# Moving the feed-forward of each token tile from two tiles behind attention to one tile behind it, in a two-layer transformer block kernel

## The chip, the cores and the metric

The kernel runs on 8 cores of one Trainium2 chip, one batch element to a core (the first four cores are one die, the others the second). The metric is the device time of the slowest core in microseconds: 458.95 as the median of 3 runs (458.87 to 460.09). The engines are named TensorE (PE in the profile, PEld its weight loads), VectorE (DVE), ScalarE (ACT) and GpSimd (POOL); SyncE (SP) issues all DMAs from one queue.

## The reference

The output is two mixing blocks, one after the other:

```
xn = layernorm(x)
x  = x + ssm(xn) + windowed_transformer(xn)      # block one
xn = layernorm(x)
x  = x + linear_attention(xn) + router_ffn(xn)   # block two
```

`ssm` is a state-space scan over 512 tokens with 16 states for each of 512 channels. `windowed_transformer` has two layers, each of them:

```
h = shift_token(x)                     # the second half of the features comes from the token before
q, k, v = heads(h @ wqkv)              # l2 norm, rotation, 8 heads of 64
x = x + local_attention(q, k, v) @ wo  # window of 128 tokens and the 128 before it
h = layernorm(shift_token(x))
a, g = split(h @ w1 + b1)              # 682 hidden features each
x = x + (a * gelu(g)) @ w2 + b2
```

A core has 512 tokens of width 256, that is 4 tiles of 128 tokens, in float32.

## The kernel before

Block one is `stage_one`, block two is `stage_two`. The order of every engine's instructions is written out by hand. The two layers of four tiles make eight tiles, `ATT`, with g from 0 to 7; below, tile g is ATT[g]. Every engine has a function or loop body `attention` for one tile, and they run these one after the other.

**PSUM.** Four banks are shared by all products of the transformer. `block_products` lists the products in order with the engine that empties each; `Banks.claim` lets TensorE write a product only when the one four places ahead of it in the list has been emptied. The order of the list and the order of each engine's program must agree. Two more banks hold rows of the scan's output matrix (`Crow`), two hold decays.

**What TensorE does in tile g:** for a tile of layer one (the second layer) to come, the turned input (`features`); the scores of tile g; the projection q of tile g+1; half of the turned probabilities (`turn_p`); projection v; the other half; projection k; then the gate products of the feed-forward of tile g-2 (`ffn_hidden`, 48 matmuls into three banks, each with two gate and two value pieces); one scan row (`ssm_row`); the turned inverse sums (`turn_sums`, bank `rb`); the product of the probabilities with v (`attend`, bank `oT`); the closing product of the feed-forward of tile g-2 (`ffn_down`); the turned q and k of tile g+1; the turned normed rows of tile g-1 (`ffn_in`, bank `nT`); and the output product `wo`.

**What the other engines do for it.** ScalarE takes the exponentials, copies banks to SBUF, widens the row sums (`widen_sums`), takes `oT`, computes the gates (`ffn_gates`, six GELUs, with a load of the GELU table ahead and of the exponential table behind), scales and shifts the turned rows (`ffn_features`), and writes the decays of the scan. VectorE takes maxima, rotates q and k, does the statistics (`norm_starts`) and the scaling (`norm_ends`) of the second layer norm, multiplies values by gates (`hidden`), adds the products to the residual `xf` (`add_rows`), and runs the scans and weighs the states. GpSimd finishes q and k (`scale_qk`), makes the scan's inputs and adds its outputs (`rows`); it works in the order of its own program. POINTS places the 32 half rows of the scan: four in each tile from tile 1 on (A to D), one ahead, three behind the last tile.

**The shifted rows.** When `wo` of tile g has been added to `xf`, SyncE copies the rows of `xf` into `xs`, one token later for the second half of the features (lines 527 to 530), in three DMAs: one for the first half, one for rows 1 to 127 and one for row 0, which comes from the last row of the tile before. `norm_starts` waits for the three. Only after them does SyncE come to the loads of tile g+1. Behind the last tile it issues the loads `values_gates` and then, in line 537, fetches x again into `xs` for tiles 2 and 3 (`x_again[1]` and `x_again[2]`); GpSimd adds these to `xf` in `add_x`.

**Behind the last tile** (the tail) stand the feed-forward of tile 6, that is (1, 2), then that of tile 7, three more half rows of the scan, the gating of the scan's output on GpSimd (`gates`), and `ssm_out`, which multiplies it by the output weights. `ssm_out` needs `gated_ready` from GpSimd for its first half and `last_gated` from VectorE for its second; VectorE's `last_states` itself waits for GpSimd's `rest_gated`. Block two begins when `ssm_out` has been added to `xf`.

```
def rows_free(sp, point):            # SyncE, after the shifted rows of each tile
    j = HALF_AT.get(point)
    if j is not None and j % 2 and (j + 7) // 2 < NS:
        load_row(sp, (j + 7) // 2)
```

## Time and profile before

| | |
|---|---|
| median of 3 runs | 458.95 us (458.87 to 460.09) |
| the profiled execution | 460.5 us |
| its span, slowest core (core 3) | 458.7 us |
| spans of the eight cores | 450.8 to 458.7 us |
| TensorE busy | 410.5 us, 90% |
| VectorE busy | 302.2 us, 66% |
| ScalarE busy | 259.6 us, 57% |
| GpSimd busy | 243.8 us, 53% |
| granted TensorE clock, core 3 | 0.974 |

The span is that of the first to the last instruction of the slowest core; 1.8 us of the execution lie around it. The profile shows all engines beside each other. A window of it tells for one stretch how long each engine was busy in it; the timeline gives the instructions of one engine in order, runs of like ones merged, with the idle time ahead of them and what released them in square brackets. The granted clock is 1.00 where TensorE runs at 2.4 GHz and 0.50 where it runs at 1.2 GHz. Within the span, tiles 1 to 7 take from 71.7 to 256.35 us, the tail from there to 284.8 us, and block two the rest.

### The profile page before, as it was taken

Reading aid. Unit: us, or ns where it says so; the run is one execution under the profiler, and the core shown is the slowest. Engines: PE = TensorE matmul, PEld = TensorE weight load, DVE = VectorE, ACT = ScalarE, POOL = GpSimd, SP = SyncE. Lnnn points to the kernel's source line nnn. Section 1 sums busy time; section 2 is a strip of 40 time slices with the busy share of each in tenths; the row PEclk is TensorE's granted clock in tenths of the full one; section 3 lists DMA queues with packets and bytes.
Section 4 is the critical chain, followed back from the end, with each engine's and each line's share of the span. In section 5 each row is a group of like instructions: output and inputs, shape, how many; then the busy total and the mean of one; then the engine's idle time right before and its main releaser. Section 6 shows DMA issues by size and latency. Waiting matters only on the chain.

```text
span 458.7 us, 6553 instructions; the slowest of 8 cores (450.8 to 458.7 us)
## 1 busy us (share of the span) xinstructions
PE 410.5 (90%) x2334; PEld 273.2 (60%) x2334; DVE 302.2 (66%) x509; ACT 259.6 (57%) x592; POOL 243.8 (53%) x140
## 2 busy tenths in 40 slices
PE   1699969579999889999996969998999999999997
PEld 1344426266858576776875867445454445877785
DVE  4392568889899999989969897720678105633321
ACT  2358666548777785868757657434387452352122
POOL 0094038297798999879798965126312004312420
PEclk9999799889999999999997989999999999999999
DMA  6878712001014101103238253000000000000000
GB/s 144 211 171 220 219 45 81 23 7 53 3 34 150 35 25 34 25 8 83 12 125 279 88 175 94 1 0 1 0 1 1 0 0 1 0 1 13 13 1 23
DMA packets 29350, 27.53 MB, mean 60 GB/s; under 512 B 14359, under 2 KB 24166, under 8 KB 29318
## 3 DMA queue, kind: packets, MB, share of 16 engines
q1 hardware_dynamic: 29318, 27.11, 20.5%
q8 instruction: 19, 0.31, 0.3%
q14 instruction: 13, 0.11, 0.1%
HBM read 25.50 MB, written 0.56 MB: 57 GB/s over the span
## 4 chain that ended last, share of the span: by engine, by line
PE 71%; DVE 13%; ACT 5%; DMA 4%; issue 3%; POOL 2%; SPq 1%; DVEq 0%; ACTq 0%; POOLq 0%
PE ps L1699 35%; PE ps L545 30%; DVE one_st L1144 4%; DMA one_xs<-one_xf 3%; PE ps L554 3%; PE ps L664 1%; DVE one_scratch L1066 1%; DMA one_xs<-in_L_attn_x 1%; DVE one_qk L1066 1%; DVE one_ssq L1207 1%; PE ps L1707 1%; ACT one_dt L799 1%; DVE one_xs L1081 1%; DVE one_nmax L1222 1%; ACT one_sm L799 1%
## 5 line engine op out<-in xcount | busy, mean ns | idle before, releaser
L1395 POOL TENSOR_TENSOR one_st<-one_brow,one_xa 128x1024 f32<-128x1024 f32 x32 | 75.4, 2362 | 6.1 <-DMA one_brow<-rows_b 2.1
L1144 DVE TENSOR_TENSOR_SCAN one_st<-ps,one_st 128x512 f32<-128x512 f32 x64 | 74.4, 1205 | 0.0
L1410 POOL TENSOR_TENSOR one_y<-one_y,one_st 128x1024 f32<-128x1024 f32 x29 | 68.5, 2362 | 5.2 <-DVE one_st L1066 5.2
L545 PE MATMUL ps<-one_wqkv,one_hT 128*128 128x512 f32 x96 | 47.7, 624 | 2.3 <-ACT one_sm L799 2.3
L545 PEld LDWEIGHTS ps<-one_hid,one_w 128*128 128x128 f32 (+1 forms) x384 | 44.7, 185 | 4.6 <-issue 2.2
L545 PE MATMUL ps<-one_hid,one_w 128*128 128x128 f32 (+1 forms) x384 | 46.6, 281 | 0.9 <-ACT one_hid L799 0.9
L799 ACT ACTIVATE ps<-one_dt 128x512 f32<-128x512 f32 x64 | 36.5, 603 | 3.9 <-DVE one_st L1144 3.9
L1380 POOL TENSOR_TENSOR one_qk<-one_qk,one_scratch 128x1024 f32<-128x1024 f32 x8 | 18.9, 2358 | 36.5 <-DVE one_scratch L1066 36.5
L799 ACT ACTIVATE one_sm<-ps,one_nmax 128x256 f32<-128x256 f32 (+1 forms) x64 | 27.7, 456 | 15.6 <-DVE one_nmax L1222 15.6
L181 ACT ACT_TABLE_LOAD x26 | 33.4, 1283 | 5.3 <-PE ps L1699 3.9
L1066 DVE TENSOR_TENSOR one_st<-one_st,ps 128x1024 f32<-128x1024 f32 x29 | 35.1, 1210 | 0.2
L2142 POOL TENSOR_TENSOR two_vt<-two_v,two_decay_k 128x1024 f32<-128x1024 f32 x3 | 6.6, 2205 | 47.1 <-PE ps L1699 29.8
L2142 POOL TENSOR_TENSOR two_ogg<-two_og,two_gate 128x512 f32<-128x512 f32 x8 | 10.2, 1277 | 39.5 <-DVE two_og L1986 39.5
L545 PEld LDWEIGHTS ps<-one_wqkv,one_hT 128*128 128x128 f32 x96 | 17.8, 199 | 17.8 <-issue 14.1
L545 PE MATMUL ps<-one_w,one_hid 128*128 128x256 f32 (+2 forms) x96 | 25.2, 405 | 0.5 <-DVE one_hid L1306 0.5
L664 PEld LDWEIGHTS ps<-one_ident,one_sm 128*128 128x128 f32 x112 | 12.5, 141 | 18.4 <-DVE one_scratch L1066 12.8
L664 PE MATMUL ps<-one_ident,one_sm 128*128 128x128 f32 x112 | 15.8, 278 | 8.0 <-DVE one_scratch L1066 7.0
L1222 DVE TENSOR_REDUCE one_nmax<-ps 128x2 f32<-128x512 f32 (+1 forms) x32 | 18.4, 618 | 5.5 <-PE ps L545 5.3
L545 PEld LDWEIGHTS ps<-one_w,one_hid 128*128 128x128 f32 (+2 forms) x96 | 17.5, 196 | 6.5 <-issue 3.7
L1385 POOL TENSOR_TENSOR one_qk<-one_qk,one_rnorm 128x1024 f32<-128x1024 f32 x8 | 15.2, 1902 | 10.5 <-ACT one_rnorm L799 10.3
L545 PE MATMUL ps<-one_hid,one_vv 128*64 128x128 f32 x224 | 15.7, 297 | 4.9 <-DVE one_hid L1306 4.9
L545 PEld LDWEIGHTS ps<-one_kT,one_qT 64*128 64x128 f32 x224 | 14.6, 197 | 6.3 <-issue 6.3
(220 smaller groups left out, 876.1 us busy)
## 6 DMA issues: line engine op xcount, KB each, us to landing
one_brow<-rows_b SPq DMA_DIRECT2D x16, 256.0 KB, 3.5
one_wqkv<-in_L_ffn_wqkv SPq DMA_DIRECT2D x2, 1536.0 KB, 9.3
one_w<-in_L_ffn_w SPq DMA_DIRECT2D x2, 1364.0 KB
one_w<-in_L_ffn_w SPq DMA_DIRECT2D x2, 640.0 KB
one_in_w<-in_L_attn_in_w SPq DMA_DIRECT2D x1, 1024.0 KB, 7.7
one_wo<-in_L_ffn_wo SPq DMA_DIRECT2D x2, 512.0 KB, 9.3
two_wq<-in_L_attn_Wq SPq DMA_DIRECT2D x1, 1024.0 KB, 6.7
two_w1t<-in_W_turned SPq DMA_DIRECT2D x1, 1024.0 KB, 15.3
```

The lines of the kernel that those rows point to most:

```text
L181: self.nc.scalar.preload_act_table_set(self.now)
L545: return pe.matmul(out, lhsT, rhs, start=first, stop=last)
L664: last = pe.transpose(bank[:, h, k, :], sm[:, p, h, k * P:(k + 1) * P], ident)
L799: return nc.scalar.activation(out, src, func, **kw)
L1066: return nc.vector.tensor_tensor(out, a, b, op)
L1144: nc.vector.tensor_tensor_scan(s, decay[:, i % 2, :], s, 0.0, ALU.mult, ALU.add).then_inc(scanned, 1)
L1222: nc.vector.tensor_reduce(nmax[:, p, :], bank[:, :, lo:], AX, ALU.max, negate=True)\
L1380: nc.gpsimd.tensor_tensor(qk[:], qk[:], sq[:], ALU.add).then_inc(rotated, 1)
L1395: nc.gpsimd.tensor_tensor(st[:, slot:slot + 2, :], row, xa[:, 2 * half:2 * half + 2, :], ALU.mult)\
L1410: nc.gpsimd.tensor_tensor(rows, rows, st[:, slot:slot + 2, :], ALU.add).then_inc(y_added, 1)
L1699: return pe.matmul(out, lhsT, rhs, start=first, stop=last)
L2142: return nc.gpsimd.tensor_tensor(out, a, b, op)
```

## The change

`behind(g)` is now tile g-1 and not tile g-2. In each tile from tile 1 on:

- TensorE turns the normed rows of tile g-1 (`ffn_in`) right behind projection k, then come `turn_sums`, `attend`, the scan row, then the gate products and the closing product of tile g-1, then the turned q and k, then `wo`.
- ScalarE does `ffn_features` of tile g-1 between its last `take` and `widen_sums`; the GELUs stand behind the copy of `oT` and not ahead of `inverse_norms`.
- VectorE does `norm_ends` right behind scan B and ahead of the rotation of k; `hidden` stands behind `normalize_out` and not ahead of `norm_ends`.
- SyncE copies row 0 of the next tile's shifted rows when a tile is done, and no longer row 0 of the same tile; the addition of the closing product waits for that copy (`add_down`).
- Behind the last tile only the feed-forward of tile 7 is left. On GpSimd the addition of x to tile 2 moves ahead of the tail's sums and gates. On VectorE `last_gates` stands ahead of `norm_starts`.

The whole arithmetic stays.

```diff
 def behind(g):
-    return ATT[g - 2] if g >= 2 else None
+    return ATT[g - 1] if g else None
...
@@ block_products
         out += [(("pT", l, t, p), "act") for p in range(2, PAIRS)]
         out += [(("k",) + ahead, "dve")] if ahead else []
-        out += hidden(*behind(g)) if behind(g) else []
+        out += [(("nT",) + behind(g), "act")] if g else []
         out += [(("rb", l, t), "act"), (("oT", l, t), "dve")]
+        out += hidden(*behind(g)) if g else []
         out += [(("down",) + behind(g), "dve")] if behind(g) else []
         out += [(("qT",) + ahead, "act"), (("kT",) + ahead, "act")] if ahead else []
-        out += [(("nT",) + ATT[g - 1], "act")] if g else []
         out += [(("wo", l, t), "dve")]
-    out += hidden(1, 2) + [(("down", 1, 2), "dve"), (("nT", 1, 3), "act")] + hidden(1, 3) + [(("out", 1), "dve"), (("down", 1, 3), "dve")]
+    out += [(("nT", 1, 3), "act")] + hidden(1, 3) + [(("out", 1), "dve"), (("down", 1, 3), "dve")]
...
@@ SyncE
                 FB.emptied(sp, ("wo", l, t))
+                if t == 0:
+                    sp.dma_start(xs[0:1, t, P:H], zero_row).then_inc(shifted[l][t], 16)
                 sp.dma_start(xs[:, t, 0:P], xf[:, t, 0:P]).then_inc(shifted[l][t], 16)
                 sp.dma_start(xs[1:P, t, P:H], xf[0:P - 1, t, P:H]).then_inc(shifted[l][t], 16)
-                before = xf[P - 1:P, t - 1, P:H] if t else zero_row
-                sp.dma_start(xs[0:1, t, P:H], before).then_inc(shifted[l][t], 16)
+                if t + 1 < NT:
+                    sp.dma_start(xs[0:1, t + 1, P:H], xf[P - 1:P, t, P:H]).then_inc(shifted[l][t + 1], 16)
...
@@ TensorE
             if behind(g):
-                ffn_hidden(*behind(g))
-            ssm_row((l, t, "C"))
+                ffn_in(*behind(g))
             turn_sums(l, t)
             attend(l, t)
+            ssm_row((l, t, "C"))
+            if behind(g):
+                ffn_hidden(*behind(g))
             if behind(g):
                 ffn_down(*behind(g))
             if ahead:
                 turn_qk(*ahead)
-            if g:
-                ffn_in(*ATT[g - 1])
             attend_out(l, t)
             ssm_row((l, t, "D"))
-        ffn_hidden(1, 2)
         ssm_row(("tail", 0))
-        ffn_down(1, 2)
         ffn_in(1, 3)
...
@@ ScalarE
             take(3)
+            if g:
+                ffn_features(*ATT[g - 1])
             widen_sums(g)
             decays((l, t, "B"))
-            if behind(g):
-                ffn_gates(*behind(g))
-            tables.hold(ACT.Exp)
             if ahead:
                 inverse_norms(g + 1)
             src = FB.filled(act, ("rb", l, t))
             if g:
                 FB.filled(act, ("wo",) + ATT[g - 1])
             free(run(oT[:], split3(src, FC), ACT.Copy), FB)
+            if behind(g):
+                ffn_gates(*behind(g))
+            tables.hold(ACT.Exp)
             decays((l, t, "C"))
             if ahead:
                 turned_qk(*ahead)
-            if g:
-                ffn_features(*ATT[g - 1])
-            else:
+            if g == 0:
                 write_decays(0)
             decays((l, t, "D"))
...
         stage_two_norms()
-        ffn_gates(1, 2)
-        tables.hold(ACT.Exp)
         decays(("tail", 0))
...
@@ VectorE
             scans((l, t, "B"))
+            if g:
+                norm_ends(*ATT[g - 1])
             if ahead:
                 rotate(*ahead, 1)
                 least_squares(*ahead)
             scans((l, t, "C"))
+            weigh_states((l, t, "B"))
+            if g == 0:
+                mean_rows()
+            normalize_out(l, t)
+            if g == 0:
+                split_rows()
             if behind(g):
                 for b in range(HIDDEN_BANKS):
                     hidden(*behind(g), b)
-            if g == 0:
-                mean_rows()
-            if g:
-                norm_ends(*ATT[g - 1])
-            weigh_states((l, t, "B"))
-            normalize_out(l, t)
-            if g == 0:
-                split_rows()
             weigh_states((l, t, "C"))
             if behind(g):
-                add_rows(("down",) + behind(g), behind(g)[1])
+                add_down(*behind(g))
             scans((l, t, "D"))
...
+        def add_down(l, t):
+
+            if t + 1 < NT:
+                dve.wait_ge(shifted[l][t + 1], 16)
+            add_rows(("down", l, t), t)
...
         weigh_states(("tail", 0))
-        for b in range(HIDDEN_BANKS):
-            hidden(1, 2, b)
+        last_gates()
         norm_starts(1, 3)
-        last_gates()
+        stage_two_rates()
         norm_ends(1, 3)
         half_row(("tail", 1))
-        stage_two_rates()
-        add_rows(("down", 1, 2), 2)
         scans(("tail", 2))
...
@@ GpSimd
         add_x(0, slice(0, 2), ("down", 1, 1))
+        add_x(1, slice(2, 3), ("down", 1, 2))
         rows(("tail", 0))
         gates(slice(2, IC), HALVES - 4, rest_gated)
         rows(("tail", 1))
         for c in range(2):
             gates(slice(c, c + 1), HALVES - 3, gated_ready)
-        add_x(1, slice(2, 3), ("down", 1, 2))
         add_x(2, slice(3, 4), ("wo", 1, 3))
```

## Rows read from the trace of the kernel before

**Rows 1.** Windows, core 3: tiles 1, 4, 5, 7 and the tail; columns as in the first line

```profile
core 3: us, PE busy (x) PEld busy (x) DVE busy (x) ACT busy (x) POOL busy (x), PEclk, DMA share, GB/s
71.70:100.10 28.40, 19.77 (x122) 12.85 (x121) 24.42 (x32) 16.69 (x45) 19.73 (x9) 0.88 0.07 24
...
152.20:177.50 25.30, 22.24 (x144) 16.06 (x142) 24.83 (x37) 18.15 (x51) 23.73 (x12) 1.00 0.09 27
177.50:203.40 25.90, 25.08 (x185) 18.76 (x184) 24.12 (x39) 20.05 (x52) 21.86 (x10) 1.00 0.09 27
...
229.00:256.35 27.35, 22.05 (x161) 17.59 (x160) 20.73 (x30) 16.41 (x44) 25.27 (x12) 0.88 0.51 170
256.35:284.80 28.45, 23.68 (x144) 20.44 (x143) 25.57 (x41) 21.34 (x57) 20.78 (x13) 0.94 0.43 144
```

**Rows 2.** Timeline of TensorE in tile 5: start us, us, instruction

```profile
189.07 5.63 PE L545 MATMUL ps<-one_hid,one_w 128*128 128x128 f32 x48
...
194.85 0.60 PE L672 MATMUL ps<-one_ident,one_turned 128*128 128x128 f32 x4
195.39 1.97 PE L545 MATMUL ps<-one_hid,one_vv 128*64 128x128 f32 x32
197.28 3.05 PE L545 MATMUL ps<-one_w,one_hid 128*128 128x256 f32 x12
```

**Rows 3.** Timeline of VectorE in tiles 4, 5 and 7

```profile
170.60 1.63 DVE L1081 TENSOR_SCALAR one_xs<-one_xs,one_mv,one_rstd 128x256 f32<-128x256 f32 x1
...
188.16 2.34 DVE L1144 TENSOR_TENSOR_SCAN one_st<-ps,one_st 128x512 f32<-128x512 f32 x2
...
196.17 0.39 DVE L1081 TENSOR_SCALAR one_xs<-one_xs,one_mv,one_rstd 128x256 f32<-128x256 f32 x1
...
240.45 0.43 DVE L1072 BATCH_NORM_STATS2 one_stat<-one_xs 128x6 f32<-128x256 f32 x1 [3.22 <-DMA one_xs<-one_xf]
```

**Rows 4.** Timeline of ScalarE in tile 5

```profile
189.76 0.59 ACT L799 ACTIVATE one_hid<-ps 128x512 f32<-128x512 f32 x1
190.24 0.72 ACT L799 ACTIVATE one_turned<-one_rsum 128x256 f32<-128x256 f32 x2
...
194.73 0.62 ACT L799 ACTIVATE one_in_w<-ps,one_col 128x128 f32<-128x128 f32 x2 [0.31 <-PE ps L545]
...
201.93 0.81 ACT L799 ACTIVATE one_hid<-ps,one_col 128x128 f32<-128x128 f32 x2
```

**Rows 5.** Timeline of TensorE in tile 1

```profile
90.57 0.63 PE L672 MATMUL ps<-one_ident,one_turned 128*128 128x128 f32 x4 [1.66 <-ACT one_turned L799]
...
95.90 1.97 PE L554 MATMUL ps<-one_ident,one_qk 128*128 128x128 f32 x8 [2.80 <-POOL one_qk L1385]
```

**Rows 6.** Timeline of TensorE in tile 7 and in the tail

```profile
246.88 3.68 PE L545 MATMUL ps<-one_hid,one_vv 128*64 128x128 f32 x32 [3.27 <-DVE one_hid L1306]
...
268.39 0.44 PE L554 MATMUL ps<-one_ident,one_xs 128*128 128x128 f32 x2 [2.57 <-DVE one_xs L1081]
269.73 7.17 PE L545 MATMUL ps<-one_hid,one_w 128*128 128x128 f32 x48 [0.90 <-ACT one_hid L799]
276.83 7.17 PE L545 MATMUL ps<-one_out_w,one_y 128*128 128x256 f32 x32
```

**Rows 7.** Timeline of SyncE's queue in the tail

```profile
261.38 7.83 SPq L537 DMA_DIRECT2D one_xs<-in_L_attn_x  x2
```

**Rows 8.** Tile one_xs from 259 to 275 us: landing of the two loads of x

```profile
DMA to landing us min/median/max: 2.8/6.4/10.0
```

**Rows 9.** Timeline of GpSimd in tile 4 and in the tail

```profile
170.18 1.90 POOL L1385 TENSOR_TENSOR one_qk<-one_qk,one_rnorm 128x1024 f32<-128x1024 f32 x1 [0.99 <-ACT one_rnorm L799]
...
263.57 2.37 POOL L1410 TENSOR_TENSOR one_y<-one_y,one_st 128x1024 f32<-128x1024 f32 x1
266.02 2.17 POOL L1425 TENSOR_TENSOR one_y<-one_y,one_xb 128x1024 f32<-128x1024 f32 x1
...
274.43 3.30 POOL L1425 TENSOR_TENSOR one_y<-one_y,one_xb 128x512 f32<-128x512 f32 x2
```

**Rows 10.** Windows, core 3: the start of the gate products in the tail

```profile
269.70:272.60 2.90, 2.87 (x13) 2.87 (x14) 2.80 (x7) 1.64 (x4) 0.61 (x1) 0.50 0.18 56
```

## The prediction

> **What bounds the kernel now.** I read first the windows of the tiles [rows 1]. In a full tile (tile 5) TensorE is busy for 25.08 of 25.90 us at full clock and VectorE for 24.12: two engines in lockstep with 0.8 us of holes on TensorE. Tile 4 has less attention and is VectorE's (24.83 of 25.30). Tile 1 is the exception: no feed-forward stands in it, and TensorE is idle for 8.6 of its 28.40 us. The chain of waits runs through TensorE's rows nearly everywhere, so I then read TensorE's timeline and asked of each product that moves what it will wait for. The reader is to see in [rows 2] that the gate products (189.07 to 194.63) stand between projection k and the turned sums, and in [rows 4] that ScalarE does not finish widening the sums before 190.24 + 0.72 = 190.96. The gate products are the cover under which norm, copies and sums become ready.
>
> **A full tile, step by step (tile 5's clock).** After the change TensorE is done with projection k at 189.07, as before, and comes to the turned rows of the tile behind. These wait for VectorE's scaling, which stands behind scan B. That scan ends at 188.16 + 2.34 = 190.50, the scaling costs 0.39 [rows 3], so the rows are ready at 190.9: a hole of 1.9. The two transposes hold TensorE for 0.2 and can be read 0.4 after their start, at 191.3. ScalarE, in order, now scales the turned rows first (0.81) and only then widens the sums (0.72) [rows 4]: 192.85. TensorE waits a second time, 1.7. The product with v follows without a wait, and so do the gate products, whose banks are long free. The closing product has lost its cover too: it used to stand behind the product with v, now it stands right behind the last gate product. But its first four pieces of six last 3.05 × 4/6 = 2.0 [rows 2], in which the last two GELUs (0.62) and VectorE's two products (about 0.6) are done, so no wait. The GELU table load falls under the gate products, the exponential one under the closing product. VectorE gets idle time but scan D ends about when the output product does, so the next tile's scores start on time. Sum for a full tile: 1.9 + 1.7 = **3.6, less 0.1 for the widening's overlap, 3.5 us**. Bounds: 0 if the hole is filled elsewhere, 4.4 if the next tile's first maxima slip by the 0.9 that VectorE still has. I take 3.5, since each end stands in a row. Tiles 2, 3, 5 and 6: 4 × 3.5 = **+14.0**.
>
> **Tile 4.** The same two holes come, but TensorE already has 25.30 − 22.24 = 3.1 of holes there [rows 1], part of them at the places where the order changes. With the 0.8 of a full tile plus 3.5 it would be 22.24 + 4.3 = 26.5, +1.2; with nothing absorbed +3.5. I take **+2.2**, between them, because about half of its holes lie ahead of projection k, which stays.
>
> **Tile 1** gains a feed-forward: 5.63 + 3.05 = 8.7 [rows 2]. The turned sums slip by 0.7, as ScalarE's 0.81 goes ahead of the widening. The wait of 2.80 for q and k goes, because the gate products now cover it, and with it the low clock after it (the eight transposes took 1.97, at full clock 1.1; about 1.3 with the two products behind) [rows 5]. 0.7 + 8.7 − 2.8 − 1.3 = **+5.3**. Bounds: 8.7 less all 8.6 of idle, +0.1, and +8.7.
>
> **Tile 7** has no projections, so the hole is longer. Before, its statistics wait 3.22 for the shifted rows [rows 3], behind loads that SyncE issued late; in the new order GpSimd comes sooner to the rows that SyncE waits for, the loads go out earlier in the tile, and row 0 is copied a tile ahead. I take that wait as gone: statistics at 237.2, scan B and scaling done at 240.65, turned sums at 242.7, about where they are now. The product with v runs at half clock as now (3.68 against 1.97) [rows 2, 6] and is done at 247.0; then gate products 6.6 (partly slow), closing product 3.05, output product 1.7: 258.6 against 256.35, **+2.2**. With the DMA wait kept it is +5.4; without the slow clock 0.
>
> **The tail.** One feed-forward (5.6 + 3.0) leaves it. If nothing else held it, TensorE would get the turned rows of tile 7 about 8.8 after the last output product (shift DMA, statistics, scaling), start the gate products at 10.0, slow again (7.17 [rows 6]), and reach `ssm_out` at 17.2 where it now reaches it at 276.83 − 256.35 = 20.5: −3 us. But GpSimd's addition of x to tile 2 now stands ahead of the tail's sums and gates. It needs a load that SyncE issues behind 2.5 MB of weights: issued at 261.38 [rows 7], and of the two loads of this kind one took 10.0 and one 2.8 [rows 8]. The first is the one in front of the traffic's end, so 10.0 is its own: it lands at 271.4, 15.0 after the end of tile 7. One row copy fewer is issued ahead of it, so I take 14.1. From there GpSimd needs the addition (1.2, an estimate: a quarter of the data of the 2.37 sum, at most that), a sum 2.4, gates 2.2, a sum 2.4, and half of 3.30 for the first gate [rows 9]: 14.1 + 1.2 + 2.4 + 2.2 + 2.4 + 1.7 = 24.0. `ssm_out` starts there and not at 17.2, after a pause of 6.8 us on TensorE, so with a slow start (7.17 + 1.6). Against 20.5 + 7.17 that is 32.8 against 27.6, **+5.2**. Bounds: −3 if the load has landed by the time, +5.2 and 2 more if it comes behind more traffic.
>
> **The clock.** Each full tile gets holes of 1.9 and 1.7 with 0.2 of work between them. The nearest rows: a wait of 1.66 is followed by transposes at full clock and one of 2.80 by slow ones [rows 5]; 2.57 and 0.90 with a short product between them are followed by gate products of 7.17 for 5.63 [rows 6, 2], at a granted clock of 0.50 [rows 10]. My 3.6 in two pieces is nearest to the last, but a little shorter in span, so I take half of the six tiles: 3 × 1.6 = **+4.8**; ends 0 and 9.6. The Trainium skill, TensorE: Matmul & The Clock Gate, Part 1, says that the default state is throttled and that activity releases it; by that rule every hole of this kind would be paid for, and the sum would be at its upper end.
>
> **Sum.** 14.0 + 2.2 + 5.3 + 2.2 + 5.2 + 4.8 = +33.7 on the profiled execution's 460.5 (458.7 of span and 1.8 around it): 494.2. That execution stands 1.55 above the median of the runs, so **492.7 us**. Block two, 174 us, is untouched.
>
> **Costed at nothing:** the row 0 copies (one fewer a layer ahead of the statistics, as many in all; SyncE's queue waits for `wo` anyway); the new wait of the closing addition for row 0 of the next tile (issued at the end of the tile before, over 20 us earlier; were it late, scan D and the output addition would queue behind it on VectorE, and TensorE's next scores behind those); table loads (same number).
>
> **Rivals.**
> (a) *The tail is not held* (0.15): x has landed when GpSimd asks. For it: GpSimd has an addition and a sum to do first. Against: 10.0 us measured. Then −3 in place of +5.2: 484.5.
> (b) *The clock falls in every tile* (0.15): 9.6 for 4.8, 497.5.
> (c) *The clock falls in none* (0.10): 487.9.
> (d) *VectorE's scaling waits for GpSimd* (0.10). In tile 4 the scaling started at 170.60 and took 1.63, ending just as GpSimd's operation of 170.18 + 1.90 did; in tile 5, beside an idle GpSimd, it took 0.39 [rows 3, 9]. In its new place it is the last thing that TensorE's hole waits for. I expect GpSimd idle there, since it gets its norms earlier and has finished its rows by then. If it isn't, 1.2 a tile in six tiles, 7 more: 500. The Trainium skill, SBUF — State Buffer, Who interferes with whom, calls the shared port pair an exclusive lock, so the scaling would wait for the whole rest of GpSimd's operation; the trace agrees, 1.63 against 0.39.
> (e) *Faster* (0.03): TensorE comes to the turned rows late anyway, so the holes don't open. Then tiles 2 to 6 cost nothing, tile 1 its lower bound 0.1, tile 7 gives the DMA wait of 3.2 back and the tail 3: 453. It decides at holes under 1 us a tile. Against: projection k ends 1.4 before scan B does, in rows.
> (f) *No effect* (0.02): gains of the tail and holes cancel, 459.
>
> **Chances and range.** The main case has 0.45. Differences under 0.3% (1.4 us) can't be told from none by this measurement. Slower 0.95, same 0.02, faster 0.03. The range takes in (a) with a part of (c) and the size of (d): 480 to 502.
>
> **What would show it.** Right: full tiles of 29 to 31 us; two waits on TensorE in each, before the transposes of `one_xs` (on VectorE's scaling) and before those of `one_turned` (on ScalarE), near 1.9 and 1.7; no wait before the closing product; in the tail GpSimd waiting for the DMA of x ahead of its addition, and `ssm_out` waiting for GpSimd's gates; slow windows behind the holes in some tiles. Wrong: no wait before the turned rows, GpSimd's addition without a wait, or a new wait of VectorE on the closing product that carries into the next scores.

## The result, and the profile of the kernel after

The changed kernel takes 500.3 us (median of 4, 498.97 to 501.02) against 458.9 for the kernel before on the same chips: a ratio of 1.090 [1.086, 1.094], or **+41.4 us**. The forecast was 492.7 with a range of 480 to 502, from +33.7 on the profiled execution. Some executions of these kernels show cores of one or both dies at a lower granted clock and take some per cent longer: times and ratios below leave them out, and where a first measurement was full of them (506.8 us for experiment 1, 514.6 us for experiment 2) the same kernel was measured again under a second label. The profiled execution of the kernel after took 498.97 us, 38.5 more than that of before. It happens to stand 1.3 below its median and that of before 1.55 above: those 2.9 us are scatter of executions, and the two traces can only explain the 38.5.

The page's chain of waits is still TensorE's (73% of the span, 71% before). GpSimd's share in it has grown from 2% to 4%, with `one_y` by name:

```profile
PE 73%; DVE 10%; ACT 7%; issue 4%; POOL 4%; DMA 1%; DVEq 0%; POOLq 0%; ACTq 0%
PE ps L547 34%; PE ps L1700 32%; DVE one_st L1142 4%; PE ps L556 3%; POOL one_y L1411 2%; PE ps L666 1%; ACT one_hid L799 1%; PE ps L674 1%; ACT one_scratch L799 1%; PE ps L1708 1%; DVE one_scratch L1064 1%; DVE one_nmax L1220 1%; ACT one_turned L799 1%; DVE one_ssq L1205 1%; DVE one_qk L1064 1%
```

Windows of the kernel after, core 7: tiles 1 to 7, the tail, block two (columns as in [rows 1]; tiles start at their first scores):

```profile
69.70:104.70 35.00, 28.63 (x182) 20.63 (x181) 26.61 (x39) 20.48 (x52) 25.65 (x12) 0.90 0.08 22
104.70:135.80 31.10, 27.06 (x183) 20.06 (x182) 24.57 (x38) 19.91 (x50) 21.66 (x10) 0.95 0.07 22
...
166.90:195.80 28.90, 24.02 (x145) 17.37 (x143) 23.19 (x38) 18.62 (x52) 22.06 (x11) 0.94 0.08 24
195.80:225.30 29.50, 25.40 (x184) 18.59 (x182) 24.26 (x38) 20.12 (x51) 22.24 (x11) 1.00 0.07 23
225.30:257.40 32.10, 28.06 (x183) 20.81 (x181) 24.20 (x37) 20.21 (x51) 25.38 (x12) 0.89 0.36 70
257.40:287.20 29.80, 22.68 (x161) 17.94 (x160) 19.82 (x31) 16.38 (x43) 18.22 (x8) 0.83 0.40 120
287.20:323.30 36.10, 18.63 (x84) 15.48 (x82) 22.92 (x34) 17.58 (x49) 18.98 (x13) 0.72 0.37 113
323.30:497.20 173.90, 169.19 (x874) 105.80 (x874) 71.87 (x134) 68.91 (x115) 42.65 (x30) 1.00 0.01 4
```

Against [rows 1]: tile 5 went from 25.9 to 29.5 at an unchanged clock of 1.00, so 3.6 us of pure waiting. Tile 6 does the same work in 32.1 at a clock of 0.89. Tile 1 went from 28.4 to 35.0, tile 7 from 27.35 to 29.8, the tail from 28.45 to 36.1. Block two takes 173.9 us in both.

Timeline of TensorE in the kernel after: tile 5, then tile 6, then tile 7's first product and the tail. A number in brackets is the idle time ahead of the instruction, with what ended it:

```profile
209.11 0.44 PE L556 MATMUL ps<-one_ident,one_xs 128*128 128x128 f32 x2 [1.62 <-DVE one_xs L1079]
211.20 0.63 PE L674 MATMUL ps<-one_ident,one_turned 128*128 128x128 f32 x4 [1.66 <-ACT one_turned L799]
211.76 1.97 PE L547 MATMUL ps<-one_hid,one_vv 128*64 128x128 f32 x32
213.89 5.63 PE L547 MATMUL ps<-one_hid,one_w 128*128 128x128 f32 x48
219.44 3.05 PE L547 MATMUL ps<-one_w,one_hid 128*128 128x256 f32 x12
...
238.64 0.44 PE L556 MATMUL ps<-one_ident,one_xs 128*128 128x128 f32 x2 [1.62 <-DVE one_xs L1079]
240.68 1.09 PE L674 MATMUL ps<-one_ident,one_turned 128*128 128x128 f32 x4 [1.60 <-ACT one_turned L799]
241.69 3.68 PE L547 MATMUL ps<-one_hid,one_vv 128*64 128x128 f32 x32
...
268.96 0.69 PE L556 MATMUL ps<-one_ident,one_xs 128*128 128x128 f32 x2 [4.60 <-DVE one_xs L1079]
...
296.08 0.69 PE L556 MATMUL ps<-one_ident,one_xs 128*128 128x128 f32 x2 [8.49 <-DVE one_xs L1079]
297.67 7.46 PE L547 MATMUL ps<-one_hid,one_w 128*128 128x128 f32 x48 [0.90 <-ACT one_hid L799]
312.42 10.10 PE L547 MATMUL ps<-one_out_w,one_y 128*128 128x256 f32 x32 [7.29 <-POOL one_y L1426]
```

The two waits, 1.62 and 1.66, stand at the two forecast places; the product with v, the gate products and the closing product follow without one. In tile 6 the same two waits are followed by slow transposes (1.09 for 0.63) and a slow product with v (3.68 for 1.97), in tile 5 by fast ones. The window of these slow products shows the granted clock at 0.50:

```profile
240.68:245.30 4.62, 4.62 (x36) 3.96 (x36) 3.45 (x3) 2.98 (x6) 4.54 (x3) 0.50 0.09 7
```

In the tail `ssm_out` waits 7.29 for GpSimd's gates. The row that held GpSimd, and the ones behind it:

```profile
302.61 1.15 POOL L1432 TENSOR_TENSOR one_xf<-one_xf,one_xs 128x256 f32<-128x256 f32 x1 [9.20 <-DMA one_xs<-in_L_attn_x]
303.71 2.34 POOL L1411 TENSOR_TENSOR one_y<-one_y,one_st 128x1024 f32<-128x1024 f32 x1
306.13 2.17 POOL L1426 TENSOR_TENSOR one_y<-one_y,one_xb 128x1024 f32<-128x1024 f32 x1
```

It waited 9.20 us for the load of x. SyncE issued it at 291.84, and it was in place 10.7 later, as the view of the tile's DMAs says (the two loads from 290 to 312 us):

```profile
DMA to landing us min/median/max: 6.1/8.4/10.7
```

**Where the 38.5 us are.** From TensorE's timelines of the slowest cores (3 before, 7 after), each tile from its first product of q and k to that of the next tile, and the last stretch to the end of `ssm_out`:

| us | before | after | more | forecast |
|---|---|---|---|---|
| tile 1 | 28.4 | 35.05 | +6.7 | +5.3, clock aside |
| tiles 2, 3, 5, 6 | 103.3 | 123.6 | +20.2 | +14.0, clock aside |
| tile 4 | 25.6 | 29.1 | +3.5 | +2.2, clock aside |
| clock, tiles 1 to 6 | | | in the rows above | +4.8 |
| tile 7 and the tail | 54.45 | 64.6 | +10.2 | +7.4 |

The sum is +40.6; in the profiled execution of after the first scores of tile 0 come 1.9 earlier (48.10 against 50.02), which leaves 38.7, and tile 0 gives back another 0.1.

The last row is that of two cores. Over all eight, the last stretch takes 50.9 to 54.45 us before and 62.8 to 64.8 after, and tile 1 27.05 to 28.5 before and 33.0 to 35.1 after. Core 3, the slowest before, is the one with the longest last stretch, so the +10.2 is on the low side: the medians of the eight cores differ by 12.5.

### The profile page after: what moved, and what is told of

Read it like the earlier page. It is cut to its first block, busy times and chain, and to the rows that moved or that the text cites. A ratio compares the mean times of both kernels' runs of the same rounds, so it can differ in the third digit from the quotient of the medians.

```text
span 497.2 us, 6559 instructions; the slowest of 8 cores (494.1 to 497.2 us)
## 1 busy us (share of the span) xinstructions
PE 424.2 (85%) x2334; PEld 282.6 (57%) x2334; DVE 299.5 (60%) x509; ACT 262.0 (53%) x592; POOL 241.5 (49%) x140
## 3 DMA queue, kind: packets, MB, share of 16 engines
q1 hardware_dynamic: 29318, 27.11, 20.5%
## 4 chain that ended last, share of the span: by engine, by line
PE 73%; DVE 10%; ACT 7%; issue 4%; POOL 4%; DMA 1%; DVEq 0%; POOLq 0%; ACTq 0%
PE ps L547 34%; PE ps L1700 32%; DVE one_st L1142 4%; PE ps L556 3%; POOL one_y L1411 2%; PE ps L666 1%; ACT one_hid L799 1%; PE ps L674 1%; ACT one_scratch L799 1%; PE ps L1708 1%; DVE one_scratch L1064 1%; DVE one_nmax L1220 1%; ACT one_turned L799 1%; DVE one_ssq L1205 1%; DVE one_qk L1064 1%
## 5 line engine op out<-in xcount | busy, mean ns | idle before, releaser
L1396 POOL TENSOR_TENSOR one_st<-one_brow,one_xa 128x1024 f32<-128x1024 f32 x32 | 75.2, 2353 | 19.4 <-DMA one_brow<-rows_b 16.2
L547 PE MATMUL ps<-one_hid,one_w 128*128 128x128 f32 (+1 forms) x384 | 48.8, 289 | 0.9 <-ACT one_hid L799 0.9
L547 PEld LDWEIGHTS ps<-one_hid,one_w 128*128 128x128 f32 (+1 forms) x384 | 47.4, 193 | 2.6 <-ACT one_hid L799 1.3
L799 ACT ACTIVATE one_in_w<-ps,one_col 128x128 f32<-128x128 f32 (+1 forms) x48 | 14.8, 363 | 40.6 <-PE ps L547 40.6
L799 ACT ACTIVATE one_sm<-ps,one_nmax 128x256 f32<-128x256 f32 (+1 forms) x64 | 27.6, 456 | 14.4 <-DVE one_nmax L1220 14.4
L1310 DVE SCALAR_TENSOR_TENSOR one_hid<-ps,one_col,one_in_w 128x128 f32<-128x128 f32 (+1 forms) x48 | 14.4, 344 | 31.7 <-ACT one_in_w L799 31.7
L556 PE MATMUL ps<-one_ident,one_xs 128*128 128x128 f32 x24 | 5.9, 366 | 29.5 <-DVE one_xs L1079 29.5
L2143 POOL TENSOR_TENSOR two_vt<-two_v,two_decay_k 128x1024 f32<-128x1024 f32 x3 | 6.6, 2205 | 47.1 <-PE ps L1700 29.8
L2143 POOL TENSOR_TENSOR two_ogg<-two_og,two_gate 128x512 f32<-128x512 f32 x8 | 10.2, 1274 | 39.5 <-DVE two_og L1987 39.5
L556 PEld LDWEIGHTS ps<-one_ident,one_xs 128*128 128x128 f32 x24 | 3.4, 179 | 35.6 <-DVE one_xs L1079 27.8
L666 PEld LDWEIGHTS ps<-one_ident,one_sm 128*128 128x128 f32 x112 | 12.5, 141 | 18.4 <-DVE one_scratch L1064 12.8
L547 PE MATMUL ps<-one_hid,one_vv 128*64 128x128 f32 x224 | 22.2, 378 | 0.0
```

The costliest lines, as they stand in the source:

```text
L547: return pe.matmul(out, lhsT, rhs, start=first, stop=last)
L556: last = pe.transpose(bank[:, i * P:(i + 1) * P], source(i), ident)
L666: last = pe.transpose(bank[:, h, k, :], sm[:, p, h, k * P:(k + 1) * P], ident)
L799: return nc.scalar.activation(out, src, func, **kw)
L1396: nc.gpsimd.tensor_tensor(st[:, slot:slot + 2, :], row, xa[:, 2 * half:2 * half + 2, :], ALU.mult)\
L2143: return nc.gpsimd.tensor_tensor(out, a, b, op)
```

## Theory and rivals

Theory: three separate costs. The two holes (some 3.5 a full tile), the clock that falls behind them, and GpSimd's addition of x, which holds the tail. Rivals: the distance of one tile costs by itself, whatever the order of the products; the clock falls for another reason than the holes; the tail is not held by the addition, but by the late start of its own chain; VectorE is the real bound, and closing the holes brings nothing.

The measurements were taken on more than one chip, so a second measure is read off the slowest core of each trace: tiles 1 to 6 together, and the rest to the end of `ssm_out`. Differences of 1 to 2 us in tile 1 and of up to 3.5 us in the last stretch also stand between the cores of one execution.

| kernel | tiles 1 to 6 | tile 7 to end of `ssm_out` | both over before |
|---|---|---|---|
| before | 157.3 | 54.45 | |
| after | 187.7 | 64.6 | +40.6 |
| x last | 187.7 | 57.1 | +33.0 |
| filled holes | 178.7 | 64.1 | +31.0 |
| both of these | 178.7 | 56.3 | +23.3 |
| old order at a distance of one | 181.2 | 64.7 | +34.1 |
| order only, distance of two | 165.2 | 52.2 | +5.6 |
| sums first | 171.5 | 63.7 | +23.5 |
| early scaling | 178.6 | 61.9 | +28.7 |
| sums first, fillers, x last | 169.6 | 55.4 | +13.2 |
| tight | 173.6 | 52.5 | +14.4 |

## The experiments

### 1. x last

```
-        add_x(1, slice(2, 3), ("down", 1, 2))
         rows(("tail", 0))
         ...
             gates(slice(c, c + 1), HALVES - 3, gated_ready)
+        add_x(1, slice(2, 3), ("down", 1, 2))
         add_x(2, slice(3, 4), ("wo", 1, 3))
```

> The changed kernel with GpSimd's addition of x to tile 2 put back behind the tail's gates. Theory: in the changed kernel GpSimd waits 9.2 us there for the DMA of x, and ssm_out starts 7.3 us after TensorE is free. Without the wait, GpSimd has the first gates ready when TensorE ends the gate products of tile 7, so ssm_out starts 7.2 earlier and is not slowed by the pause: about 9 us less, 491 us, and the tiles unchanged. Rival: the tail is set by VectorE's half rows and the shifted rows; then the wait only moves, and the time falls by under 2 us, to 498 or more.

> The same kernel as e1_x_last (GpSimd's addition of x to tile 2 back behind the tail's gates), since its first measurement was disturbed. Theory as there: about 9 us less than the changed kernel, 491 us. Rival: 498 or more.

The measurement under the second label gave 493.0 us (492.63 to 493.33), ratio 1.072 [1.069, 1.075]: **7.3 less** than the changed kernel, where 9 was expected; the rival (498 or more) falls. Timeline of TensorE in the tail:

```profile
300.13 0.69 PE L556 MATMUL ps<-one_ident,one_xs 128*128 128x128 f32 x2 [10.57 <-DVE one_xs L1079]
301.71 8.05 PE L547 MATMUL ps<-one_hid,one_w 128*128 128x128 f32 x48 [0.90 <-ACT one_hid L799]
309.69 7.17 PE L547 MATMUL ps<-one_out_w,one_y 128*128 128x256 f32 x32
```

`ssm_out` now follows the gate products at once and lasts 7.17, as before: the addition was what held it, and the held start had also made it slow (10.10). The missing 2 us stand in the first row, where the wait for `one_xs` has grown from 8.49 to 10.57. The same kernel's VectorE and GpSimd at that place:

```profile
297.71 2.36 DVE L1079 TENSOR_SCALAR one_xs<-one_xs,one_mv,one_rstd 128x256 f32<-128x256 f32 x1
```

```profile
297.75 2.17 POOL L1426 TENSOR_TENSOR one_y<-one_y,one_xb 128x1024 f32<-128x1024 f32 x1
```

The scaling took 2.36 and ended at 300.07, with GpSimd's operation that began at the same time and ended at 299.92. In the kernel after it took 0.41, while GpSimd sat waiting for x, and in the tail of the kernel before 2.38:

```profile
295.61 0.41 DVE L1079 TENSOR_SCALAR one_xs<-one_xs,one_mv,one_rstd 128x256 f32<-128x256 f32 x1 [0.34 <-ACT one_rstd L799]
```

```profile
265.96 2.38 DVE L1081 TENSOR_SCALAR one_xs<-one_xs,one_mv,one_rstd 128x256 f32<-128x256 f32 x1
```

With GpSimd set free, the two engines meet, as they did before the change. The Trainium skill, SBUF — State Buffer, Who interferes with whom, calls their shared port pair an exclusive lock; the trace agrees, 2.36 against 0.41. So what rival (d) of the prediction describes is real, but in another place than the prediction feared.

### 2. Filled holes

Dummy transposes of the identity into the bank that the next real product overwrites: 12 ahead of the turned rows, 10 ahead of the turned sums (from tile 1 on). They leave the order and every other engine alone.

```
+        def busy(bank, n):
+            for _ in range(n):
+                pe.transpose(bank[:, 0:P], ident, ident)
         def turn_sums(l, t):
             bank = FB.claim(pe, ("rb", l, t))
+            if l * NT + t:
+                busy(bank, 10)
         ...
         def ffn_in(l, t):
+            busy(FB.claim(pe, ("nT", l, t)), 12)
             pe.wait_ge(n_ready, l * NT + t + 1)
```

> The changed kernel with idle work for TensorE in both holes of each tile: 12 transposes of the identity ahead of the turned rows and 10 ahead of the turned sums, into the banks that the real transposes overwrite. Nothing is left out. Theory: the two holes stay as long as they are, 1.6 us each, but TensorE's clock no longer falls behind them, in tiles 2, 3, 4 and 6 at least: granted clock 1.00 there, each 1.6 to 2.9 us shorter, about 8 us less in all, 492 us. Rival: VectorE's chain follows the period, or the clock falls for another reason (the 8 cores' common load); then the filler gains nothing, or costs what it lasts, 500 us or more.

> The same kernel as e2_filled_holes, since its first measurement was disturbed on every run. Theory as there: full clock in tiles 2 to 6, each 29.2 to 29.5 us long, some 8 to 10 us less in all, 490 to 492 us. Rival: 500 or more.

The second label gave 490.2 us (488.77 to 490.84), ratio 1.065 [1.061, 1.068]: **10.1 less**, where 8 to 10 were expected, for a kernel that does more on TensorE; the rival (500 or more) falls. Its TensorE in tile 6, where the kernel after was slow:

```profile
232.98 0.44 PE L556 MATMUL ps<-one_ident,one_xs 128*128 128x128 f32 x2 [0.31 <-DVE one_xs L1086]
234.93 0.66 PE L680 MATMUL ps<-one_ident,one_turned 128*128 128x128 f32 x4 [0.42 <-ACT one_turned L806]
235.51 1.97 PE L547 MATMUL ps<-one_hid,one_vv 128*64 128x128 f32 x32
```

The real products start as late as before, so the holes are still paid for, but the product with v takes 1.97 in tile 6 as in every other full tile, on all eight cores. Tile by tile, after less this kernel is 1.1, 1.7, 1.7, 1.7, 0.1 and 2.9 us in tiles 1 to 6: **9.0 us of clock**. And this kernel shows the holes alone: tiles 1 to 6 take 178.7 - 157.3 = 21.4 more than before, where the prediction's terms for them, clock aside, sum to 14.0 + 2.2 + 5.3 = 21.5. In tile 1 the separation is rough: this kernel takes 34.0 there, and three cores of the changed kernel, whose clock held, took 33.05.

### 3. Both of these

The two edits together, unchanged, to see whether the terms add up.

> The changed kernel with both edits together: the fillers ahead of the turned rows and the turned sums, and the addition of x behind the gates. Theory (two separate terms): the low clock costs the tiles 10.1 and the held tail 7.3, so 500.3 - 10.1 - 7.3 = 482.9, expected 481 to 485, and what is left over the kernel before, about 24, is the holes and the lost overlap alone. Rival (the two share a part, as the tail is slow for want of clock as well): less is given back, 486 to 489.

Measured 490.2 and 490.8 us. The kernel before took 465.3 on that chip (a single execution, so no interval), a difference of 24.9 and 25.6. The number of us itself misses the expectation (481 to 485), and falls above even the rival's 486 to 489; it can't be compared with them, because that chip was slower for both kernels: TensorE's granted clock was lower in block two as well, which no edit touches (0.96 against 1.00 on the profiled cores, 181.6 us against 174.7 for the same products). The expected difference was 24, the rival's 27 to 30. Block one alone, from the table above, is a second measure: the two edits by themselves took 9.6 and 7.6 off 40.6, which leaves 23.4, and together they leave 23.3. The two terms add, and the rival falls.

### 4. Old order at a distance of one

The gate products ahead of the turned sums again, on all three engines, the rest as in the kernel after.

```
             if behind(g):
                 ffn_in(*behind(g))
+            if behind(g):
+                ffn_hidden(*behind(g))
+            ssm_row((l, t, "C"))
             turn_sums(l, t)
             attend(l, t)
-            ssm_row((l, t, "C"))
-            if behind(g):
-                ffn_hidden(*behind(g))
```

> The changed kernel, one tile behind, with the old order: gate products ahead of the turned sums and the product with v, on ScalarE and VectorE too. It tells what the distance costs without the order. Theory: the hole of 1.6 ahead of the turned rows stays, since it comes from the distance; the second shrinks from 1.6 to about 1.0, the time of ScalarE's scaling, as the gate products cover the widening. 4 us less from the holes, up to 9 less where the clock then holds: 488 to 497 us. Rival: the order was the cause, and with the old one the tiles come back to 26 us: 475 us or less.

493.8 and 494.0 us, two executions, so no interval; inside the expected range. The rival (475 or less) falls. Timeline of TensorE in tile 6:

```profile
235.19 0.44 PE L556 MATMUL ps<-one_ident,one_xs 128*128 128x128 f32 x2 [1.62 <-DVE one_xs L1079]
236.53 7.36 PE L547 MATMUL ps<-one_hid,one_w 128*128 128x128 f32 x48 [0.90 <-ACT one_hid L799]
244.05 0.60 PE L674 MATMUL ps<-one_ident,one_turned 128*128 128x128 f32 x4
```

With the gates as a cover the turned sums wait for nothing, but the gates themselves now wait 0.90 for ScalarE's scaled rows, and start slow (7.36 for 5.63). So the hole ahead of the turned rows belongs to the distance, the one ahead of the turned sums to the order; the order as changed is worth 6 us the wrong way here, as 1.6 of wait is traded for 0.9. What is left with the old order is still some 34.5 over the kernel before: most of the 41.4 comes with the shorter distance, here together with the held tail.

### 5. Order only

The kernel before, distance of two, with turned sums and the product with v ahead of the gate products.

```
+            turn_sums(l, t)
+            attend(l, t)
+            ssm_row((l, t, "C"))
             if behind(g):
                 ffn_hidden(*behind(g))
-            ssm_row((l, t, "C"))
-            turn_sums(l, t)
-            attend(l, t)
```

> The kernel before, still two tiles behind, with only the order changed: turned sums and product with v ahead of the gate products, on ScalarE and VectorE too. It tells what the order costs without the shorter distance. Theory: the gate products no longer cover the widening of the sums, so a hole of 1.9 us opens behind projection k in tiles 2 to 6: 10 us, and up to 1.6 more a tile where the clock falls, 469 to 477 us. The tail and tile 1 stay. Rival: the shorter distance costs everything and the order nothing; then 459 to 461 us.

465.4 and 467.9 us, ratio 1.015 [1.004, 1.026]: +5 to +8, which the interval just separates from none, where +10 to +18 was expected. TensorE in tile 6:

```profile
222.16 0.63 PE L672 MATMUL ps<-one_ident,one_turned 128*128 128x128 f32 x4 [1.87 <-ACT one_turned L799]
222.71 1.97 PE L545 MATMUL ps<-one_hid,one_vv 128*64 128x128 f32 x32
```

The hole is the expected 1.87. The total came out lower than expected because tile 4 takes 25.3 us and so pays nothing for its hole (25.6 before), and because the clock fell in few tiles: tiles 2, 3 and 6 take 1.7 to 2.1 us more each, tile 5, with the slow clock, 3.7. On the profiled cores tile 1 is 1.3 shorter than before and the last stretch 2.3, but that lies within what the eight cores of the kernel before show among themselves, so it is no gain that can be put down to the order. Behind that single wait, two of tiles 1 to 6 were slow on this core (the product with v took 3.12 in tile 1 and 3.42 in tile 5), none to three on the others.

Together with experiment 4 this tells the two halves of the change apart. The order alone costs +5 to +8 at a distance of two and some +6 at a distance of one; the distance, with what goes with it in the tail, costs some 34.5 with the old order. The rival "the distance costs by itself" is thus true for the larger part, though what it costs hangs on the order: tiles 1 to 6 take 181.2, 187.7 or, in the next experiment, 171.5 us at a distance of one.

### 6. Sums first

The turned sums ahead of the turned rows, so that the first wait can cover the second; ScalarE's and the banks' order to match.

```
+            turn_sums(l, t)
             if behind(g):
                 ffn_in(*behind(g))
-            turn_sums(l, t)
             attend(l, t)
```

> The changed kernel with the turned sums ahead of the turned rows, and on ScalarE the widening first, then the copy of the turned sums, then the scaled turned rows. The second hole should go, since the turned rows are ready while the sums are turned and ScalarE's scaling runs under the product with v. Theory: the product with v starts 2.2 us earlier in each of tiles 2 to 6 (1.6 of hole and the 0.6 by which the sums were late), one hole of 1.4 is left, and the clock falls in fewer tiles: 13 us from the holes and up to 8 from the clock, 479 to 487 us. Rival: only the wait moves, from the sums to the gate products, which then wait for the scaled rows; then 498 or more.

483.7 us (480.88 to 484.04), ratio 1.051 [1.044, 1.058], as expected: the two holes have become one of 1.87 (1.4 was expected), ahead of the sums, and on the profiled core the clock holds in tiles 2 to 6 (27.7 to 27.9; tile 4 25.7). TensorE in tile 6:

```profile
228.86 0.63 PE L675 MATMUL ps<-one_ident,one_turned 128*128 128x128 f32 x4 [1.88 <-ACT one_turned L800]
229.32 0.38 PE L557 MATMUL ps<-one_ident,one_xs 128*128 128x128 f32 x2
229.63 1.97 PE L548 MATMUL ps<-one_hid,one_vv 128*64 128x128 f32 x32
```

Block one is 17.1 less than in the changed kernel, of which 16.2 in tiles 1 to 6: of the 30.4 that these gained by the change, more than half came from two waits in a row in place of one, with the clock behind them.

### 7. Early scaling

```
+            if g:
+                norm_ends(*ATT[g - 1])
             scans((l, t, "B"))
-            if g:
-                norm_ends(*ATT[g - 1])
```

> The changed kernel with VectorE's norm and scaling of the tile behind ahead of scan B instead of behind it. Theory: the first wait (1.6) needs the scaling and goes, since the scaling then ends 2.3 earlier; the second (1.6) hangs on ScalarE's two passes and stays, and one wait alone lets the clock fall more rarely: tiles 27.6 to 28.6 for 29 to 31, total 483 to 491. Rival: the scaling now meets GpSimd at work in the full tiles and takes 1.6 to 2.3 for 0.4 as it did in tile 4 of the last kernel, or scan B is late for the norms of k: the wait only moves, 495 to 501.

493.4 and 495.4 us, 28 and 30 over before on the slower chip of experiment 3, where +24 to +32 was expected; no interval. TensorE in tiles 5 and 6:

```profile
205.84 0.44 PE L556 MATMUL ps<-one_ident,one_xs 128*128 128x128 f32 x2 [0.51 <-DVE one_xs L1079]
207.94 0.63 PE L674 MATMUL ps<-one_ident,one_turned 128*128 128x128 f32 x4 [1.66 <-ACT one_turned L799]
...
236.32 0.63 PE L674 MATMUL ps<-one_ident,one_turned 128*128 128x128 f32 x4 [2.07 <-ACT one_turned L799]
236.88 3.07 PE L547 MATMUL ps<-one_hid,one_vv 128*64 128x128 f32 x32
```

The first wait goes (none or 0.5), the second stays or grows to 2.1, as ScalarE's two passes behind the transposes are not moved. Full tiles take 28.4 or 29.8, the longer ones with the slow clock, where 27.6 to 28.6 was expected for all.

### 8. What is left

Sums first with x last, and 8 fillers ahead of the turned sums, as in the diffs of experiments 1, 2 and 6 (with `busy(bank, 8)`):

> Turned sums ahead of the turned rows with ScalarE's orders after it, the addition of x behind the gates, and 8 dummy transposes ahead of the turned sums. Theory: sums first gave 483.7, the tail gives back 7.3, and the clock term left in that kernel (granted clock 0.954 to 0.961 against 0.965 to 0.972 with the fillers) about 3: 473.5, expected 471 to 477, so still over the kernel before. Rival (the holes were the whole cost and with the clock held VectorE has no cost of its own): 462 to 467.

476.7, 477.0 and 479.6 us, 11 to 14 over before on the same slower chip; 14.6 was expected. Block one alone is 13.2 over. Tiles 1 to 6 take 12.3 of that: tile 1 4.5, tiles 2, 3, 5 and 6 1.6 to 2.0 each, tile 4 0.2. Tiles 2 to 6 are as long as in "sums first" without fillers, since the hole stays and the clock already held there. Then sums first with x last and without fillers, but with the widening ahead of ScalarE's square of k and the scaling ahead of scan B, so that nothing should be late at all ("tight"); ScalarE's part of it:

```
+            widen_sums(g)
             if ahead:
                 square(*ahead, 1)
             take(3)
-            widen_sums(g)
-            decays((l, t, "B"))
             ...
             if g:
                 ffn_features(*ATT[g - 1])
+            decays((l, t, "B"))
```

> The changed kernel with every wait met that the theory names: turned sums ahead of turned rows, the widening ahead of the squares of k, VectorE's scaling ahead of scan B, the scaled rows ahead of decays B, and GpSimd's addition of x to tile 2 behind the gates. Theory: in each of tiles 2 to 6 there are under 0.8 us of holes behind projection k, so the tile is 26.5 to 27 us at full clock, and the tail is 9 us shorter than in the changed kernel: 500 less 3 x 6, less 9 of clock, less 9 of tail, 461 to 468 us. Rival: with TensorE's holes gone VectorE is the bound, whose 24.3 us of work a tile now wait for ScalarE's roots and decays; then the tiles stay at 28 and more, 470 us or more.

475.5 and 474.3 us, ratio 1.032 [1.027, 1.037]: a **miss**, by 6 at least, and on the rival's side (470 or more). TensorE and VectorE in tile 4:

```profile
171.04 0.63 PE L675 MATMUL ps<-one_ident,one_turned 128*128 128x128 f32 x4 [0.66 <-ACT one_turned L800]
172.62 0.44 PE L557 MATMUL ps<-one_ident,one_xs 128*128 128x128 f32 x2 [0.95 <-DVE one_xs L1080]
...
176.86 8.14 PE L548 MATMUL ps<-one_hid,one_w 128*128 128x128 f32 x48 [2.45 <-DVE one_scratch L1065]
```

```profile
170.32 2.25 DVE L1080 TENSOR_SCALAR one_xs<-one_xs,one_mv,one_rstd 128x256 f32<-128x256 f32 x1 [0.51 <-ACT one_rstd L800]
172.49 2.32 DVE L1143 TENSOR_TENSOR_SCAN one_st<-ps,one_st 128x512 f32<-128x512 f32 x2
```

With the holes closed the gate products wait for VectorE's rotation of k (its bank is theirs): 2.45 here, 0.66 to 1.54 in tiles 2, 3, 5 and 6. VectorE is the next to be waited for, and in tile 4 its scaling meets GpSimd again (2.25, ended 172.57, GpSimd's operation from 170.07 for 2.35 ended 172.42); the gate products behind that wait run slow, and tile 4 takes 30.6 us (25.7 in "sums first, fillers, x last"). Full tiles take 27.4 to 28.1, not 26.5 to 27. In block one "tight" is 14.4 over the kernel before on this core (on five of the others tiles 1 to 6 take 172.0 us and not 173.6), against 13.2: closing the remaining waits brought nothing.

## Why the prediction was right or wrong

**The direction and the mechanism of the full tiles were right**: two waits in each, 1.62 and 1.66 for 1.9 and 1.7, at the places named, on the engines named; no wait before the closing product; full tiles of 29.5 to 32.1 us, for 29 to 31; GpSimd's addition waiting for x and `ssm_out` for GpSimd. With the clock taken out (experiment 2) tiles 1 to 6 cost 21.4 where the terms say 21.5. That this agrees to 0.1 is luck in part, as two errors cancel: full tiles +3.2 to +3.6 (3.5 forecast), tile 4 +1.9 (2.2), tile 1 +5.6 (5.3). In tile 4 the wait of VectorE's scaling for GpSimd vanished with its new place (0.39 for 1.63), which the prediction had not counted there.

**The term that was mis-sized is the clock.** The prediction took half of six tiles, +4.8, with 9.6 as the upper end; it measured 9.0 (10.1 by the medians of whole runs). On the profiled core only tile 5 of tiles 1 to 6 kept its clock, and tile 6 paid 2.9 for an assumed 1.6, as the transposes, the product with v and the start of the gate products were all slow. I had judged each wait by its own length (1.66 was followed by fast transposes in [rows 5]), and counted half as a compromise; what I should have weighed more is that the nearest pair, 2.57 and 0.90 with a short product between them [rows 6], was followed by half clock at once [rows 10]. The Trainium skill, TensorE: Matmul & The Clock Gate, Part 1, says that activity releases the throttle. Experiment 2, where mere activity in the holes kept the clock, agrees with it, 1.97 for 3.68 in tile 6; the prediction's reading, that every hole would then be paid for, does not hold to the letter, as tile 5 shows. Rival (b), "in every tile", 497.5, was nearer than the main case.

On the profiled executions the sum was 4.8 short (38.5 for 33.7): 4.1 in tiles 1 to 6, all of it the clock's, and 2.8 in tile 7 and the tail, less the 2.0 by which the kernel after was ahead when tile 0 was done. The other 2.8 of the 7.6 between 492.7 and 500.3 are scatter of the executions.

**The tail was held as forecast, and longer.** Load 10.7 for 10.0; `ssm_out` started 25.2 after the end of tile 7 for 24.0 and lasted 10.10 for 8.77, as its slow start went on for longer: +2.5 over the term. Tile 7 was +2.5 for 2.2, without the DMA wait of 3.2 in its statistics, as forecast. That these two terms came so near hangs on the core that was read: on the eight cores tile 7 took 23.5 to 27.8 us before and 29.1 to 29.7 after.

**The tail's lower bound was wrong.** Rival (a) said that without the held start the tail would gain 3 us on before. Experiment 1 took the hold away, and `ssm_out` started 309.69 - 289.17 = 20.5 after the end of tile 7, and before it was 20.5 as well: the gain is nil (20.0 to 20.6 on the eight cores, for 17.1 to 21.4 before). The prediction's 10.0 to the first gate product became 12.5, mostly since VectorE's scaling ran into GpSimd (2.36; the changed kernel, with 0.41, has its first gate product 10.5 after tile 7), and the gate products took 8.05 for 7.17. So taking one feed-forward out of the tail brought nothing: where the feed-forward stood, TensorE now waits for VectorE's scaled rows (10.57 for 2.57), and the feed-forward that tile 1 receives costs 5.6 there.

**Costed at nothing, and nothing**: the row 0 copies, the closing addition's wait for them, and table loads show no wait of their own on TensorE. **Rival (d)** did not come in the full tiles of the changed kernel (0.39 in each). The meeting itself came elsewhere: in the tail of the kernel before and of experiment 1 (2.38 and 2.36), and in "tight" in tiles 3, 4 and 6 (1.29, 2.25 and 0.97).

**What stays open.** Why tile 5 kept its clock, with the same two waits to within 0.06 us as tile 6, isn't settled. It isn't a property of the tile: in the same execution tile 5 was slow on cores 1, 2, 4 and 6, with the same waits, and on cores 1, 2 and 6 it was tile 1 that kept its clock (33.05 us for 35.05). The product with v of tile 5 on core 1, behind waits of 1.63 and 1.66:

```profile
209.84 3.21 PE L547 MATMUL ps<-one_hid,one_vv 128*64 128x128 f32 x32
```

So the length of the waits alone doesn't decide it; the runs show counts and no rule. The 1.1 us between 9.0 (tiles) and 10.1 (medians) may lie in the last stretch, where the fillers stand too: it took 61.2 to 64.1 us on the eight cores for 62.8 to 64.8.

## What to carry to other kernels

Before bringing a consumer nearer to its producer, write down for each product on the busiest engine when its input is ready and what stands ahead of it: work that looks merely late may be the cover for two handoffs, and handoffs in series (scaling, transpose, scaling, widening) each open a hole, while started together they share one (experiment 6, 17 us with the clock). Price a pair of short waits on TensorE with the slow clock behind it, and try cheap filler products in a hole that can't be closed. And when one engine is set free, look whom it meets next: here GpSimd met VectorE, and 2 of the 9 us expected were lost again.

## What the runs showed of the hardware

- Behind two waits of 1.6 us (2.1 and 1.6 in tile 4) with 0.44 us of transposes between them, the product with v ran slow in tiles 2, 3, 4 and 6 on all eight cores, and in tile 5 on four of them. Behind a single wait of 1.9 it ran slow in one of tiles 1 to 6 on each core (experiment 6) or in none to three (experiment 5). With 22 short transposes in the holes it was fast in all six tiles on all eight cores. The Trainium skill, TensorE: Matmul & The Clock Gate, A second HAM failure mode: psum-queue depth-cycling, describes another kernel, cycling through PSUM banks, whose clock swings because TensorE idles briefly and often; the tiles here behave like that, at 9 us of 500.
- A more idle TensorE can be slower even for its last product: `ssm_out` took 10.10 behind a wait of 7.29, and 7.17 behind none.
- A VectorE scaling of 128x256 took 0.39 to 0.41 alone. Where it began beside a GpSimd operation that had more than that to run, it ended 0.14 to 0.16 us after it, in all the traces of the slowest cores; it had then taken 2.36 in experiment 1 and 2.25 in "tight".
